# A vision tower on eight cores: the soft scores in two passes over doubled q and k rows, and a new order of the steps

## The diff under test

Four things are done at once.

1. q and k of the soft attention are made in all 32 rows of a head: the 16 values stand twice (`soft.pqk` multiplies with weights that hold them twice). The low buffer then holds, for q, the low part in both halves; for k, the whole k in the upper 16 rows and its low part in the lower 16 rows. A new step `soft.key` (GpSimd in the new order, for all images but those given to ScalarE) multiplies the high k by a mask, so that its upper rows keep the high part, row 16 holds ones and the rest zeros. The scores are then two passes of 32 rows in place of three, 16 products a group in place of 24, and the maxima go into the low q. The rough scores take the high q and the whole k, and so wait for `soft.lo` and no longer for `soft.hi` alone.
2. Products of ones stand ahead of a step's first waits instead of behind them; 14 in place of 22 are run at the start.
3. The patches of image 0 are fetched on ScalarE's DMA queue and not on SP's; the constants that are needed late are written in a step of their own.
4. `SEQUENCE` is replaced as a whole (places and engines of all steps; only its soft rows are cut in here).

```diff
-    add("soft.pqk", "PE", (960, 1140), "setup.wqk setup.ones embed.xT0 embed.xT1", "SS", "soft.lo0 soft.lo1")
+    add("soft.pqk", "PE", (960, 1140), "setup.wqk embed.xT0 embed.xT1", "SS", "soft.lo0 soft.lo1")
-        add(f"soft.lo{h}", "DVE", (950, 1045), f"soft.hi{h}")
+        add(f"soft.lo{h}", "DVE", (1010, 1105), f"soft.hi{h} setup.ones")
+    either("soft.key", {"POOL": (1900, 1940), "ACT": (720, 830), "DVE": (880, 970)}, "soft.lo0 soft.lo1")
-        add(f"soft.pmx{g}", "PE", (270, 450), "soft.hi0 soft.hi1", ...)
+        add(f"soft.pmx{g}", "PE", (270, 450), "soft.lo0 soft.lo1 consts.later", ...)
-        add(f"soft.psc{g}", "PE", (655, 835), f"move.max{2 * g} move.max{2 * g + 1} soft.lo0 soft.lo1", ...)
+        add(f"soft.psc{g}", "PE", (470, 650), f"move.max{2 * g} move.max{2 * g + 1} soft.key", ...)
...
-    BEGIN = {"POOL": 8600.0, "PE": 7300.0}
+    BEGIN = {"POOL": 3950.0, "DVE": 4250.0, "PE": 5700.0}
...
-        "soft.psc0": "107T 143T 250T 328T 458T 572T 710T 797T",
+        "soft.psc0": "103T 173T 251T 331T 461T 589T 709T 809T",
+        "soft.key": "97P 164A 183P 298A 405P 499P 708P 750P",
...
-        FIRST_CONSTS, ONES_MADE, FIRST_FILLERS = len(fills), 2, 22
+        FIRST_CONSTS, ONES_MADE, FIRST_FILLERS = len(fills), 2, 14
...
+            def keys_masked(self, i):
+
+                for h in (0, 1):
+                    self.wait(f"soft.lo{h}", i)
+                keys = qk_high[:, i % D_QK, :, 1, :]
+                if self.key == "ACT":
+                    made = nc.scalar.activation(keys, keys, ACT.Identity, bias=sixteenth, scale=upper)
+                else:
+                    made = (nc.gpsimd if self.key == "POOL" else nc.vector).tensor_scalar(keys, keys, upper, sixteenth, ALU.mult, ALU.add)
+                made.then_inc(engine_done[self.key]["soft"], 1)
...
             for k in (0, 1):
                 weights([(W_map[:, 3 * k:3 * k + 3], wmap[:, 3 * k:3 * k + 3])], map_loaded[k])
-                patches(sp, 0, k)
...
             def scores_for_max(i, g):
...
-                        rows = rows_from(turned(g, j))
-                        last = mm(banks[j][0:T, t * ROWS:(t + 1) * ROWS], qk_high[rows, d, j, 0, soft_rows(t)], qk_high[rows, d, j, 1, :],
+                        first = HEAD_ROWS * turned(g, j)
+                        rows = slice(first, first + DH)
+                        last = mm(banks[j][0:T, t * ROWS:(t + 1) * ROWS], qk_high[rows, d, j, 0, soft_rows(t)], qk_low[rows, d, j, 1, :],
...
             def scores_soft(i, g):
 
-                for h in (0, 1):
-                    pe.wait_ge(*done(f"soft.lo{h}", i))
+                pe.wait_ge(*done("soft.key", i))
                 for p in (2 * g, 2 * g + 1):
                     pe.wait_ge(*maxima_placed(i, p))
                 banks, d = vacant_quad(f"soft.psc{g}", i), i % D_QK
-                passes = ((qk_high, qk_high), (qk_high, qk_low), (qk_low, qk_high))
+                passes = ((qk_low, qk_high), (qk_high, qk_low))
...
             for step, i in plan.order["PE"]:
                 name, k = numbered(step)
+                kept_streaming(step, i)
                 for need in first_need.pop(step if step in first_need else name, ()):
                     pe.wait_ge(*need)
-                kept_streaming(step, i)
                 run[step if step in run else name](i, *k)
...
                 for j in range(4):
-                    last = copy(Wqk[rows_from(j), :, :, 0:DH], placed_weights()[rows_from(j), :, 0:2, j % 2])
+                    for half in (slice(0, DH), slice(DH, HEAD_ROWS)):
+                        last = copy(Wqk[rows_from(j), :, :, half], placed_weights()[rows_from(j), :, 0:2, j % 2])
...
+            for k in (0, 1):
+                patches(act, 0, k)
...
             def qk_low_part(i, h):
...
-                v.tensor_tensor(qk_low[:, i % D_QK, banks].rearrange("p j s r -> p j (s r)"), bank("soft.pqk", i, h)[:, :, 0:2 * ROWS],
-                                qk_high[:, i % D_QK, banks].rearrange("p j s r -> p j (s r)"), ALU.subtract).then_inc(dve_done["soft"], 1)
+                v.tensor_tensor(qk_low[:, d, heads, 0, :], made[:, :, 0:ROWS], qk_high[:, d, heads, 0, :], ALU.subtract)
+                v.scalar_tensor_tensor(qk_low[:, d, heads, 1, :], qk_high[:, d, heads, 1, :], lower_neg, made[:, :, ROWS:2 * ROWS],
+                                       ALU.mult, ALU.add).then_inc(dve_done["soft"], 1)
```

More of the change, by code:

```diff
@@ L100, in step_table @@
     for k in (0, 1):
-        add(f"move.x{k}", "ACT", (420, 4200), f"load.high{k}-{D_XT} load.low{k}-{D_XT} {'setup.x1@first' if k else ''} setup.addends@1 setup.rest@2")
+        add(f"move.x{k}", "ACT", (420, 4200), f"load.high{k}-{D_XT} load.low{k}-{D_XT} setup.addends@1 setup.rest@2")
         either(f"load.high{k}", {"ACT": (585, 690), "DVE": (680, 770)}, f"move.x{k} embed.ptok1-1")
@@ L115, in step_table @@
     add("embed.xw", "POOL", (1080, 1110), "embed.xc")
-    add("embed.xn", "DVE", (536, 630), f"embed.rstd embed.xw soft.pz2-{D_XP}")
-    add("embed.pxT0", "PE", (310, 540), "embed.xn", "G", "embed.xT0")
+    add("embed.xn", "DVE", (536, 630), f"embed.rstd embed.xw soft.pz2-{D_XP} consts.later@1")
+    add("embed.pxT0", "PE", (360, 590), "embed.xn", "G", "embed.xT0")
     either("embed.xT0", {"ACT": (397, 492), "DVE": (480, 580)}, "embed.pxT0 soft.pqk-1")
-    add("embed.pxT1", "PE", (115, 330), "embed.xn", "G", "embed.xT1")
+    add("embed.pxT1", "PE", (160, 375), "embed.xn", "G", "embed.xT1")
     either("embed.xT1", {"ACT": (215, 340), "DVE": (274, 368)}, "embed.pxT1 soft.pqk-1")
-    add("soft.pqk", "PE", (960, 1140), "setup.wqk setup.ones embed.xT0 embed.xT1", "SS", "soft.lo0 soft.lo1")
+    add("soft.pqk", "PE", (960, 1140), "setup.wqk embed.xT0 embed.xT1", "SS", "soft.lo0 soft.lo1")
     for h in (0, 1):
         either(f"soft.hi{h}", {"ACT": (711, 836), "DVE": (890, 985)}, "soft.pqk " + " ".join(f"soft.psc{g}-{D_QK}" for g in range(GROUPS)))
-        add(f"soft.lo{h}", "DVE", (950, 1045), f"soft.hi{h}")
+        add(f"soft.lo{h}", "DVE", (1010, 1105), f"soft.hi{h} setup.ones")
+    either("soft.key", {"POOL": (1900, 1940), "ACT": (720, 830), "DVE": (880, 970)}, "soft.lo0 soft.lo1")
     for g in range(GROUPS):
-        add(f"soft.pmx{g}", "PE", (270, 450), "soft.hi0 soft.hi1", "SS", f"soft.mx{2 * g} soft.mx{2 * g + 1}")
+        add(f"soft.pmx{g}", "PE", (270, 450), "soft.lo0 soft.lo1 consts.later", "SS", f"soft.mx{2 * g} soft.mx{2 * g + 1}")
         for p in (2 * g, 2 * g + 1):
@@ L131, in step_table @@
     for g in range(GROUPS):
-        add(f"soft.psc{g}", "PE", (655, 835), f"move.max{2 * g} move.max{2 * g + 1} soft.lo0 soft.lo1", "SS", f"soft.p{2 * g} soft.p{2 * g + 1}")
+        add(f"soft.psc{g}", "PE", (470, 650), f"move.max{2 * g} move.max{2 * g + 1} soft.key", "SS", f"soft.p{2 * g} soft.p{2 * g + 1}")
         for p in (2 * g, 2 * g + 1):
@@ L138, in step_table @@
         either(f"soft.z{g}", {"ACT": (232, 345), "DVE": (274, 365)}, f"soft.pz{g} soft.pzt-1")
-    add("soft.pzt", "PE", (1080, 1265), "soft.z0 soft.z1 soft.z2 setup.wv", "S", "soft.hm")
+    add("soft.pzt", "PE", (1130, 1315), "soft.z0 soft.z1 soft.z2 setup.wv", "S", "soft.hm")
     add("soft.rden", "DVE", (225, 315), "soft.pzt")
@@ L142, in step_table @@
     either("soft.H", {"POOL": (830, 870), "DVE": (475, 570)}, f"soft.hm fixed.H2-{D_H}")
-    either("soft.H0", {"POOL": (555, 592), "DVE": (265, 358)}, "soft.H")
+    either("soft.H0", {"POOL": (555, 592), "DVE": (265, 358)}, "soft.H consts.later")
     add("qkv.bn", "DVE", (530, 623), "soft.H0 qkv.x2-1")
@@ L199, in step_table @@
     for u in range(NE):
-        add(f"experts.pe{u}", "PE", (900, 1090), f"experts.pe{u - 1} experts.pe{u - 2}" if u >= 2 else "experts.pe0" if u else "route.low setup.bias1_e", "G", f"experts.acc{u}")
+        add(f"experts.pe{u}", "PE", (945, 1135), f"experts.pe{u - 1} experts.pe{u - 2}" if u >= 2 else "experts.pe0" if u else "route.low setup.bias1_e", "G", f"experts.acc{u}")
         add(f"experts.acc{u}", "DVE", (775, 873), f"experts.pe{u} " + (
@@ L223, in step_table @@
     for name, engine, took, after in (
-            ("x1", "DMA", (0, 4200), ""),
-            ("W_map0", "DMA", (5700, 5700), ""), ("W_map1", "DMA", (1500, 1500), "setup.W_map0"), ("addends", "DMA", (5600, 5600), "setup.W_map1"),
-            ("Wa", "DMA", (2000, 2000), "setup.addends"), ("rest", "DMA", (7500, 7500), "setup.Wa"), ("biases_e", "SP", (1950, 5000), "setup.rest"),
+            ("W_map0", "DMA", (4200, 4200), ""), ("W_map1", "DMA", (2200, 2200), "setup.W_map0"), ("addends", "DMA", (3600, 3600), "setup.W_map1"),
+            ("Wa", "DMA", (1500, 1500), "setup.addends"), ("rest", "DMA", (4500, 4500), "setup.Wa"), ("biases_e", "SP", (1950, 5000), "setup.rest"),
             ("addend", "DVE", (476, 569), "setup.addends"),
-            ("place", "POOL", (1650, 1700), "setup.addends"), ("ones", "DVE", (120, 200), "setup.addends"),
```

(63 more changed lines are left out.)

## The program it belongs to

```python
# 64 images, 196 patches of 768 values, width 192, 12 heads of 16
tokens = einsum('npi,di->npd', patches, W_map) + b_map          # + class token, + positions
x = (tokens - mean) / sqrt(var + eps) * ln_w + ln_b             # over the whole image
q, k, v = (einsum('bshd,hed->bshe', xh, W) + b for W, b in ((Wq, bq), (Wk, bk), (Wv, bv)))
att = softmax(einsum('bshd,bthd->bhst', q, k) / sqrt(16), axis=-1)   # "soft"
h = tokens + einsum('bhst,bthd->bshd', att, v)
h = concat([cls_tok, h], axis=1)                                # 198 rows
h = h + fixed_point_attention(layernorm(h))                     # "fixed"
h = h + two_of_eight_experts(layernorm(h))                      # "experts"
```

## Where the time went without the edit

| | |
|---|---|
| median of 3 runs | 278.36 us |
| lowest, highest | 277.49, 293.33 us |
| the profiled execution's own time | 277.44 us |
| its span, slowest core (4) | 275.6 us |
| spans of all cores | 272.4 to 275.6 us |
| mean granted clock, cores 0 to 3 / cores 4, 6, 7 | 0.994 to 1.000 / 0.981 to 0.983 |
| busy: TensorE, VectorE, ScalarE, GpSimd | 94%, 84%, 63%, 31% |

### Profiler output for the unedited kernel

How to read it: one execution, slowest core, us unless ns; L and a number is a source line. 1 busy time by engine, 2 the same in 40 slices (tenths; PEclk the granted TensorE clock), 3 DMA queues, 4 the chain that set the end, 5 groups by cost and what they waited for, 6 DMA issues and landing times. The chain is left out here.

```text
span 275.6 us, 9179 instructions; the slowest of 8 cores (272.4 to 275.6 us)
## 1 busy us (share of the span) xinstructions
PE 259.8 (94%) x3418; PEld 215.3 (78%) x3418; DVE 230.6 (84%) x574; ACT 173.2 (63%) x322; POOL 86.6 (31%) x136
## 2 busy tenths in 40 slices
PE   7799999999979999999989899999999999999992
PEld 7688887877858876787977787787977778798982
DVE  7654888789996798889797998888698968899995
ACT  3043678485864999876578787887684787622200
POOL 7350525172655160224555020112530101423210
PEclk9999999999985899999999999999999999999999
DMA  6922242527154340530143023304243610100010
GB/s 163 275 91 57 78 92 50 120 74 169 38 134 97 99 121 6 130 115 8 20 91 90 3 48 75 85 12 106 88 102 107 179 46 22 32 30 29 2 36 27
DMA packets 28116, 21.71 MB, mean 79 GB/s; under 512 B 12495, under 2 KB 24933, under 8 KB 28073
## 3 DMA queue, kind: packets, MB, share of 16 engines
q1 hardware_dynamic: 25369, 16.50, 24.3%
q10 hardware_dynamic: 2704, 4.62, 6.3%
HBM read 13.89 MB, written 6.08 MB: 72 GB/s over the span
## 5 line engine op out<-in xcount | busy, mean ns | idle before, releaser
L1662 DVE TENSOR_REDUCE nm<-P 99x4 fp32r<-99x788 f32 x48 | 45.1, 970 | 2.1 <-PE P L1326 1.8
L1486 ACT ACTIVATE PA<-P 99x792 f32<-99x792 f32 x48 | 37.9, 831 | 9.1 <-PE P L1342 8.9
L1460 ACT ACTIVATE S<-P 99x792 int16<-99x792 f32 x48 | 39.1, 827 | 5.7 <-PE P L1353 4.6
L1852 DVE SCALAR_TENSOR_TENSOR acc<-P,gate,acc 128x192 f32<-128x192 f32 (+1 forms) x91 | 36.5, 415 | 2.4 <-DVE gate L1832 0.3
L1432 PE MATMUL P<-ones 99*99 99x99 f32 x188 | 24.9, 261 | 1.5 <-DVE W_map_low L815 1.1
L1217 PE MATMUL P<-W_map_high,XT_high 128*99 128x192 f32 x96 | 25.2, 263 | 1.2 <-POOL xTC_low L1931 0.8
L1432 PEld LDWEIGHTS P<-ones 99*99 99x99 f32 x188 | 20.4, 166 | 5.2 <-DVE W_map_low L815 1.3
L1218 PE MATMUL P<-W_map_low,XT_high 128*99 128x192 f32 x96 | 24.2, 252 | 0.0
L1219 PE MATMUL P<-W_map_high,XT_low 128*99 128x192 f32 x96 | 24.2, 252 | 0.0
L1257 PE MATMUL P<-We_high,xTC_high 128*128 128x384 f32 (+3 forms) x52 | 21.0, 405 | 1.2 <-DVE acc L1852 1.0
L1363 PE MATMUL P<-SB,vB 99*32 99x198 f32 x384 | 21.6, 336 | 0.4 <-DVE SB L812 0.4
(11 more groups left out here) (193 smaller groups left out, 714.6 us busy)
## 6 DMA issues: line engine op xcount, KB each, us to landing
heads_scratch<-parts SPq DMA_DIRECT2D x30, 148.5 KB, 3.0
stB<-heads_scratch SPq DMA_DIRECT2D x15, 297.0 KB, 3.3
XT<-x_dram ACTq DMA_DIRECT2D x12, 294.0 KB, 3.2
qk_high<-nm SPq DMA_DIRECT2D x96, 0.8 KB
XT<-x_dram SPq DMA_DIRECT2D x4, 294.0 KB, 7.8
SB<-w_e_dram SPq DMA_DIRECT2D x3, 384.0 KB, 4.5
out_dram<-acc SPq DMA_DIRECT2D x5, 192.0 KB
PA<-wmap_dram SPq DMA_DIRECT2D x2, 288.0 KB, 4.2
```

The source lines that it names most:

```text
L1460: return nc.scalar.activation(dst, src, ACT.Copy, scale=scale)
L1486: nc.scalar.activation(PA[0:T, (PAIRS * i + p) % D_PARTS].rearrange("p h c r -> p h (c r)"), bank(f"soft.psc{p // 2}", i, p % 2)[0:T, :, 0 ...
L1662: v.tensor_reduce(nm[:, i % D_MAX, p], scores[:, :, :, 1:], AX.X, ALU.max, negate=True)\
L1852: v.scalar_tensor_tensor(acc[r, d, t, :], bank(f"experts.pe{u}", i)[r, o + e * W:o + (e + 1) * W], gate[r, i % D_XTC, t, 2 * q + e:2 * q + ...
```

## Measured

Slower: a run takes 4.1% more time than it did.

The changed kernel takes 288.85 us (median of 4 runs, 288.07 to 295.35) where the kernel before takes 277.93 us: a ratio of 1.041, 95% interval 1.032 to 1.050. It is slower. All ratios here compare only executions in which neither group of four cores, 0 to 3 or 4 to 7, fell behind the other and none stands far above the fastest.

The account below looks back on a forecast made before the run. The prediction took TensorE to bound the kernel between about 60 and 220 us. Its terms summed as 278.4 - 3.6 - 1.2 + 0.5 = 274.1 us, set to 273.7 us for the re-sought order, range 270.0 to 277.8 us.

Parts of the forecast that it names:

- One pass less on TensorE gains 3.6 us: Exact scores, 60 to 220 us: 24 steps lose 4.3 us, about 20 where TensorE bounds, so 3.6 us gained.
- The mask step "mostly hides behind" the travel of the maxima; with later rough scores and one more VectorE instruction, 0.5 us lost: Mask step beside the maxima's travel, rough scores awaiting low parts, one more VectorE instruction per 16 low parts: 0.5 us lost.
- The first product comes 1.5 us earlier, worth 1.2 us: At the start: patches on their own queue, conversions reordered; first product 1.5 us earlier, 1.2 us reaching the end.
- The re-sought order may win a little: Order of the whole kernel: might win a little beyond the summed 274.1 us, so 273.7 us was said.
- Strongest way to the slower side: a stretch at half clock, 281 us: Rough-score and mask-step waits open TensorE gaps, new order brings half clock on some core: 281 us; over 2% slower, 0.04.

## Looking back

### Why the prediction was wrong

The prediction was 273.7 us, a gain of 4.7 us; measured were 288.85 us, a loss of 10.9 us.

**The main cause is TensorE's clock.** In the changed kernel every core runs TensorE at half clock for 20 to 31 us in all, in one or two stretches between 79 and 130 us. Each first fall came behind waits for VectorE: on four cores at 79 to 81 us, behind one of 0.75 to 0.81 us; on the other four at 96 to 99 us, behind two more, of 0.9 and of 1.9 to 2.1 us. Core 5, the slowest, had 2.48 of 4 us busy at 92 us, and then a clock of 0.51 from 100 to 130 us. With these holes, and one of 2.26 us behind them, filled with products of ones, all cores of the profiled execution held full clock from 40 to 268 us and the kernel took 282.3 us in place of 288.9 us, although that is more work. The core that never lost its clock in that run ended at 274.4 us; core 5 of the changed kernel ends at 286.4 us, a difference of 12.0 us. The Trainium skill, TensorE: Matmul & The Clock Gate, section "A second HAM failure mode: psum-queue depth-cycling", describes this: TensorE pauses briefly between groups of products as it goes through its PSUM banks, and its clock drops for it. The trace agrees as to the pauses and the drop: the wait of 1.92 us ended when VectorE had emptied a bank. It doesn't show the clock going to and fro; one fall lasted up to 31 us.

**The clock isn't all of it.** Cores with a mean clock of 0.990 or more end at a median of 272.7 us in the kernel before, 273.2 us with the old products in the new order (three passes, rough scores from the high parts, no mask step), and 275.2 us with the new products and the holes filled. So with the clock held the new products lose 2.0 us where 3.6 us were to be gained. By an estimate from these medians, some 2.5 of the 10.9 us lost are not the clock, and the rest is.

The steps of the prediction, one by one:

- *One pass less on TensorE gains 3.6 us.* The work did go (a step of 16 products and not 24), but little of the time. The first and last output projections, on one core each, bound the stretch in which most of the work lies. Old products; new products with the holes filled; new products with the third pass put back:

```profile
L1416 PE MATMUL P<-Wp,zB x64: 323/326/406, 112.2 to 240.4; 128*99 128x192 f32 x64
```

```profile
L1422 PE MATMUL P<-Wp,zB x64: 323/326/406, 114.8 to 242.3; 128*99 128x192 f32 x64
```

```profile
L1417 PE MATMUL P<-Wp,zB x64: 323/326/407, 115.3 to 243.7; 128*99 128x192 f32 x64
```

  Between first and last they take 128.2, 127.5 and 128.4 us. The pass is worth 0.9 us there, and no gain shows ahead of it, so the term was some 3 us too large: TensorE's 94% busy share stood for an engine that keeps pace with VectorE, which was busy 3.8 to 4.0 of 4 us around TensorE's waits, and not for one that bounds.
- *The mask step "mostly hides behind" the travel of the maxima; with later rough scores and one more VectorE instruction, 0.5 us lost.* This was the step that failed worst. At full clock the new products come to the first projection at 114.8 to 116.2 us (six cores of the two runs with added products of ones), the old ones at 112.2 to 113.7 us (three cores). The one more VectorE instruction alone costs more than the whole term: a low part takes 1.01 us of VectorE and not 0.91, which makes some 1.6 us for 16 of them, an estimate. The mask step's part is this: on GpSimd the one of image 4 lengthens a VectorE instruction from 2.10 to 3.07 us, and moved to ScalarE it gives 0.97 us back. The Trainium skill, SBUF — State Buffer, section "Who interferes with whom", has the rule: a VectorE instruction with two inputs in SBUF and a GpSimd instruction that reads SBUF take turns, each for its whole length. The trace agrees: it took 0.95 us with GpSimd idle, and with the mask step it waited out three GpSimd instructions in a row. But with that step moved the cores at full clock ended at 275.0 us (median of 11), hardly earlier than 275.2 us, so the mask step counts by the hole that it lengthens, which costs the clock, and not by its own time. These microseconds fall where TensorE has no other work, so they become holes.
- *The first product comes 1.5 us earlier, worth 1.2 us.* It came at 7.95 to 9.35 us, against 8.56 to 8.69 us. Two things were misread. VectorE was not free from 4.2 us: in both kernels it writes another constant, from about 4.4 to 6 us, and on the four fastest cores after, the first conversion on VectorE starts right behind that, at 5.95 us. And both first transfers were taken at their old length: issued at once on two queues, the weights' transfers took 6.6 us and not 4.2, which on core 5 held the conversion back to 6.4 us. So four cores start up to 0.6 us earlier, and the slowest core 0.5 us later than before; nothing of the 1.2 us reached the end. And the new start costs clock: in the changed kernel and all six variants of it one to seven cores of the profiled execution ran at half clock for a while before 43 us, in the kernel before none.
- *The re-sought order may win a little.* With the old products it ended where the kernel before ends (ratio 1.001, 0.998 to 1.005) when the clock held. But in it TensorE waits 1.11 and 1.06 us where the clock is at stake, and 11 of 96 core clocks fell under 0.965. It seems to have used up the margin that the new products then needed. Neither part alone explains the outcome: in the old order, with the new start, the new products took 294.1 us, slower still and mostly not by the clock.
- *Strongest way to the slower side: a stretch at half clock, 281 us.* The mechanism was named and mis-sized. It was put on some core, at 281 us; it was 20 to 31 us on all eight, and its chance should have been far above 0.04. The half-clock stretch before (80 to 92 us on cores 4, 6 and 7, behind a wait of 0.8 us that all eight cores had) showed already how little idle time tipped it there.

What stays open: which part of the 2.0 us that the new products cost at full clock comes from the rough scores' wait for the low part; which part of the new start (the queue of the patches, the order of conversions, the place of the products of ones) brings on the early falls, as it was never put back alone; and why the clock falls early on some cores and not on others in one and the same program.

### What to carry to other kernels

Where a profile shows a stretch at half clock on a few cores, treat TensorE's fill there as a budget: a change that takes products away and adds waits on VectorE can move all cores into it, and a core of this kernel lost up to 12 us by it. One wait near 77 us shows how fine the edge is: with 0.42 to 0.44 us none of eight cores lost the clock behind it, with 0.71 to 0.72 us one, with 0.75 to 0.81 us four. Before counting a shorter TensorE step as gained, look at what VectorE is doing in the same windows; at 3.97 of 4 us busy, as on core 5 at 92 us, it sets the pace. Before counting an engine as free at the start, read every row of it, constants too. When a step is put on GpSimd because it has time, look at which two-input VectorE instructions run beside it.

### What the runs showed of the hardware that was not expected

- The clock did not come back quickly. On core 5 TensorE's records filled 30.00 of 30.00 us and the clock stayed at 0.51; with 23 products of ones in the first holes, two cores lost it at 109 to 112 us and had it back after some 3 us. The Trainium skill, TensorE: Matmul & The Clock Gate, section "What's actually happening", says that activity releases the throttle; here busy records alone did not for about 30 us on the slowest core.
- The same program on the eight cores of one execution fell in different places: in the changed kernel at 96 to 99 us on cores 0, 1, 5 and 7, already at 79 to 81 us on 2, 3, 4 and 6 (on 2 and 3 twice for 10 us or more).
- With the old products in the new order, idle stretches of 0.71 and 1.11 us left core 2 at full clock and were followed by half clock from 97 to 120 us on core 7 (span 272.4 and 283.9 us). So such a kernel's time is a matter of chance from run to run: 276.4 to 290.0 us.
